# ScalarE normalises the router's rows, statistics without drains, and no loops in the later stages

### What does this kernel compute?

```python
x = x + 0.5 * ffn0(layernorm(x))   # x @ W.T + b + (x @ V_r) @ C.T
x = x + attn0(layernorm(x))        # 16 heads; a router picks the keys that are kept
x = x + 0.5 * ffn0(layernorm(x))
x = x + 0.5 * ffn1(layernorm(x))   # 32 experts, the top 8 of each row weighted, and a shared one
x = x + attn1(layernorm(x))        # 16 heads, low-rank additions to the weights
x = x + 0.5 * ffn1(layernorm(x))

# router of attn0, on its normalised input h
h1 = relu(h @ r_w1.T + r_b1)
scores = sigmoid(sigmoid(h1 @ r_w2.T + r_b2))
# per batch and head the top 102 of 256 positions stay as keys

def layernorm(x):  # over the last axis
    return (x - mean) / sqrt(var + 1e-5)
```

### What does the change do?

In the front, the router's rows are normalised on ScalarE as x * rstd + shift. GpSimd computes shift = -mean * rstd with two more operations per batch. Statistics are written straight into `moments` by `bn_aggr`, without a copy, and semaphores take the place of the drains; the second statistics of a batch come one step later. The router's later stages are one step later on all engines. In ffn0 the loops of TensorE, ScalarE and GpSimd, and in experts those of TensorE, ScalarE, VectorE and the DMA engine's stream, are written out.

```diff
 ffn0, TensorE (ScalarE and GpSimd likewise):
-                    with pe.Fori(1, BATCH // 2 - 1) as two:
-                        for par in range(2):
-                            product_step(pe, two * 2 + par, par)
-                            transpose_step(pe, two * 2 + (par + 2), par)
-                    for b in range(BATCH - 2, BATCH):
+                    for b in range(2, BATCH):
                         product_step(pe, b, b % 2)
+                        if b + 2 < BATCH:
+                            transpose_step(pe, b + 2, b % 2)
...
 front, GpSimd:
-                    def pool_step(t, par, inputs, outputs):
-                        if inputs:
-                            rstds(pool, t * TPB, TPB, t, par, s_first)
-                        if outputs:
-                            rstds(pool, (t - 3) * TPB, TPB, t - 3, 3 - par)
-
-                    for t in range(4):
-                        pool_step(t, t % 2, True, t >= 3)
-                    with pool.Fori(2, BATCH // 2) as two:
-                        for par in range(2):
-                            pool_step(two * 2 + par, par, True, True)
-                    for t in range(BATCH, BATCH + 3):
-                        pool_step(t, t % 2, False, True)
+                    for t in range(BATCH + 4):
+                        if t < BATCH:
+                            rstds(pool, t * TPB, TPB, t, t % 2, s_first)
+                        if t >= 4:
+                            b = t - 4
+                            two = slice(b * TPB, (b + 1) * TPB)
+                            rstds(pool, b * TPB, TPB, b, 2 + b % 2)
+                            pool.wait_ge(s_rstd, b + 1)
+                            nc.gpsimd.tensor_tensor(shift[:, two], moments[:, two, 0], rstd[:, two],
+                                                    ALU.mult).then_inc(s_product, 1)
+                            pool.wait_ge(s_product, b + 1)
+                            nc.gpsimd.tensor_scalar(shift[:, two], shift[:, two], -1.0, None, ALU.mult).then_inc(s_shift, 1)
...
 front, VectorE:
+                    def read_rows(slot, b, done, emptied):
+                        wait(dve, emptied, b)
+                        for i in range(TPB):
+                            last = nc.vector.bn_stats(bnst[:, slot + i, :], X[:, b * TPB + i, :])
+                        last.then_inc(done, 1)
+
+                    def moments_of(slot, b, read, done):
+                        dve.wait_ge(read, b + 1)
+                        for i in range(TPB):
+                            last = nc.vector.bn_aggr(moments[:, b * TPB + i, :], bnst[:, slot + i, :])
+                        last.then_inc(done, 1)
+
                     def dve_step(t, par):
                         if t < BATCH:
-                            stats(dve, t * TPB, TPB, s_first[0])
+                            read_rows(0, t, s_read_in, s_first[0])
+                        if 4 <= t <= BATCH + 3:
+                            dve.wait_ge(s_xup, t - 3)
+                            dve.wait_ge(s_xn, t - 3)
+                            read_rows(TPB, t - 4, s_read_out, s_stat)
+                        if t < BATCH:
+                            moments_of(0, t, s_read_in, s_first[0])
                         if 1 <= t <= BATCH:
                             apply_step(t - 1, 1 - par, 0, s_first[2], s_xnT_ps, s_xn)
+                        if 4 <= t <= BATCH + 3:
+                            moments_of(TPB, t - 4, s_read_out, s_stat)
                         if 3 <= t <= BATCH + 2:
                             b = t - 3
                             dve.wait_ge(s_ffn, b + 1)
                             x2 = X[:, bass.ds(b * TPB, TPB), :]
                             nc.vector.scalar_tensor_tensor(x2, PS[:, FO + 1 - par, 0:SEQ].rearrange("p (t h) -> p t h", t=TPB),
                                                            0.5, x2, ALU.mult, ALU.add).then_inc(s_xup, 1)
-                            stats(dve, b * TPB, TPB)
-                        if 5 <= t:
-                            apply_step(t - 5, 1 - par, TPB, s_rstd, s_rxnT_ps, s_rxn)
...
-                    for t in range(2, BATCH + 5):
+                    for t in range(2, BATCH + 4):
...
 front, TensorE:
-                    for t in range(1, BATCH + 8):
+                    for t in range(1, BATCH + 9):
                         if t - 2 in range(BATCH):
                             product(t - 2)
                         if t - 1 in range(BATCH):
                             transposes(t - 1, 0, F, s_xn, s_xT, s_xnT_ps)
+                        if t - 8 in range(BATCH):
+                            scores(t - 8)
                         if t - 7 in range(BATCH):
-                            scores(t - 7)
+                            hidden(t - 7)
                         if t - 6 in range(BATCH):
-                            hidden(t - 6)
-                        if t - 5 in range(BATCH):
-                            if t - 5 == 0:
+                            if t - 6 == 0:
                                 pe.wait_ge(s_eff, 1)
-                            wait(pe, s_h1, t - 6)
-                            transposes(t - 5, TPB, H, s_rxn, s_rxT, s_rxnT_ps)
+                            wait(pe, s_h1, t - 7)
+                            transposes(t - 6, TPB, H, s_rxn, s_rxT, s_rxnT_ps)
...
 front, ScalarE:
+                    def normalise(b):
+                        act.wait_ge(s_shift, b + 1)
+                        wait(act, s_rxnT_ps, b - 1)
+                        for i in range(TPB):
+                            T = b * TPB + i
+                            last = nc.scalar.activation(xn[:, b % 2, TPB + i, :], X[:, T, :], ACT.Identity,
+                                                        bias=shift[:, T:T + 1], scale=rstd[:, T:T + 1])
+                        last.then_inc(s_rxn, 1)
+
+                    for t in range(1, BATCH + 8):
                         if t - 1 in range(BATCH):
                             copy(t - 1, xT, F, s_xnT_ps, s_ffn, s_xT)
+                        if t - 7 in range(BATCH):
+                            rectify(t - 7)
+                        if t - 5 in range(BATCH):
+                            normalise(t - 5)
                         if t - 6 in range(BATCH):
-                            rectify(t - 6)
-                        if t - 5 in range(BATCH):
-                            copy(t - 5, r_xT, H, s_rxnT_ps, s_h1_ps, s_rxT)
-                        if t == half_rows + 7:
+                            copy(t - 6, r_xT, H, s_rxnT_ps, s_h1_ps, s_rxT)
+                        if t == half_rows + 8:
                             scores_of(0)
...
 experts, the order of steps; run_flat becomes run, for all engines:
-            def run(step, engine):
-                step(0, -1, -2, 0, True, False, False)
-                step(1, 0, -1, 1, True, True, False)
-                with engine.Fori(1, SUPERS // 2 - 1) as two:
-                    for par in range(2):
-                        step(two * 2 + par, two * 2 + (par - 1), two * 2 + (par - 2), par, True, True, True)
-                for n in range(SUPERS - 2, SUPERS):
-                    step(n, n - 1, n - 2, n % 2, True, True, True)
-                step(SUPERS, SUPERS - 1, SUPERS - 2, 0, False, True, True)
-                step(SUPERS + 1, SUPERS, SUPERS - 1, 1, False, False, True)
-
-            def run_flat(step):
+            def run(step):
                 step(0, -1, -2, 0, True, False, False)
                 step(1, 0, -1, 1, True, True, False)
                 for n in range(2, SUPERS):
                     step(n, n - 1, n - 2, n % 2, True, True, True)
...
 experts, the stream that issues DMAs:
-                    for n in range(2):
-                        sp_step(sp, n, n)
-                    with sp.Fori(1, SUPERS // 2) as two:
-                        for par in range(2):
-                            sp_step(sp, two * 2 + par, par)
-                            if turn == 1:
-                                store(sp, two * 2 + (par - 2))
+                    for n in range(SUPERS):
+                        sp_step(sp, n, n % 2)
+                        if turn == 1 and n >= 2:
+                            store(sp, n - 2)
```

More of the change, by code:

```diff
@@ L65, in program @@
         rstd = sb("rstd", [P, TILES])
+        shift = sb("shift", [P, TILES])
         minus_half = sb("minus_half", [P, TPS])
@@ L172, in program @@
         s_rxn = sem("s_rxn")
+        s_read_in = sem("s_read_in")
+        s_read_out = sem("s_read_out")
+        s_product = sem("s_product")
+        s_shift = sem("s_shift")
         s_rxnT_ps = sem("s_rxnT_ps")
@@ L411, in _ @@
                         copy_step(act, b, b)
-                    with act.Fori(1, BATCH // 2) as two:
-                        for par in range(2):
-                            copy_step(act, two * 2 + par, par)
+                    for b in range(2, BATCH):
+                        copy_step(act, b, b % 2)
```

(37 more changed lines are left out.)

### What does the profiler show before the change?

How to read it: one execution, slowest core, us unless ns; L and a number is a source line. 1 busy time by engine, 2 the same in 40 slices (tenths; PEclk the granted TensorE clock), 3 DMA queues, 4 the chain that set the end, 5 groups by cost and what they waited for, 6 DMA issues and landing times. The chain is left out here.

```text
span 1294.4 us, 25652 instructions
## 1 busy us (share of the span) xinstructions
PE 1090.0 (84%) x8748; PEld 539.5 (42%) x8748; DVE 984.9 (76%) x2245; ACT 818.0 (63%) x1297; POOL 523.8 (40%) x657
## 2 busy tenths in 40 slices
PE   6837888888765899999999588888885899999998
PEld 3413444444343344444444244444442344444443
DVE  7885888888755778777888488888883677777775
ACT  1354888888712566666665388888883466666664
POOL 4460021111123566666666101111102466666664
PEclk9866999999967899999999699999997899999999
DMA  6000000000001556666553000000001666666552
GB/s 215 1 6 2 2 2 3 2 3 2 2 1 38 120 110 131 132 132 122 107 103 67 0 2 2 2 2 2 2 2 28 122 118 139 141 140 138 122 123 55
DMA packets 46746, 78.92 MB, mean 61 GB/s; under 512 B 4550, under 2 KB 12172, under 8 KB 46252
## 3 DMA queue, kind: packets, MB, share of 16 engines
q1 hardware_dynamic: 46636, 77.49, 28.3%
HBM read 74.20 MB, written 3.28 MB: 60 GB/s over the span
## 5 line engine op out<-in xcount | busy, mean ns | idle before, releaser
L1015 DVE TENSOR_REDUCE mz<-PS 128x2 f16<-128x512 f32 x512 | 331.0, 691 | 85.7 <-PE PS L777 80.8
L1369 POOL TENSOR_TENSOR stacks<-hid,hid_hi 128x512 f16<-128x512 f32 x256 | 295.5, 1160 | 218.6 <-ACT hid_hi L1263 218.6
L953 ACT ACTIVATE probs<-PS 128x1024 f32<-128x1024 f32 x256 | 261.7, 1022 | 52.5 <-PE PS L769 51.7
L1273 ACT ACTIVATE PS<-PS,m_bg 128x512 f32<-128x512 f32 x256 | 169.1, 660 | 165.6 <-PE PS L1201 165.2
L1309 DVE TENSOR_TENSOR probs<-PS,w_wide 128x512 f32<-128x512 f32 x256 | 176.0, 687 | 106.7 <-ACT PS L1273 92.7
L1314 DVE SCALAR_TENSOR_TENSOR hid<-PS,m_bu,probs 128x512 f32<-128x512 f32 x256 | 192.3, 751 | 11.1
L274 POOL TENSOR_TENSOR var_eps<-moments,epsilon 128x2 f32<-128x2 f32 (+1 forms) x88 | 17.6, 200 | 444.9 <-DVE moments L1053 388.0
L1263 ACT CAST hid_hi<-hid 128x512 f16<-128x512 f32 (+1 forms) x272 | 166.0, 610 | 38.5 <-DVE hid L1314 37.5
L800 PE MATMUL PS<-probs,vp 128*32 128x256 f32 x2048 | 140.0, 392 | 1.9 <-ACT probs L953 1.9
L769 PE MATMUL PS<-stacks 32*128 32x256 f16 x1024 | 101.5, 275 | 27.4 <-ACT probs L953 16.9
L1199 PE MATMUL PS<-x_hi,wg_hi 128*128 128x512 f16 x272 | 105.1, 386 | 4.5 <-DVE probs L1309 4.5
(11 more groups left out here) (171 smaller groups left out, 1747.7 us busy)
## 6 DMA issues: line engine op xcount, KB each, us to landing
w_wide<-w_scratch SPq DMA_DIRECT2D x128, 512.0 KB, 11.4
out_dram<-X SPq DMA_DIRECT2D x8, 256.0 KB, 16.0
w_wide<-wg_dram SPq DMA_DIRECT2D x1, 1088.0 KB, 8.1
w_wide<-wu_dram SPq DMA_DIRECT2D x1, 1088.0 KB, 10.2
w_wide<-wd_dram SPq DMA_DIRECT2D x1, 1088.0 KB, 10.9
w_scratch<-wT SPq DMA_DIRECT2D x16, 64.0 KB, 1.6
X<-x_dram SPq DMA_DIRECT2D x1, 768.0 KB, 5.1
sel<-sel_dram SPq DMA_DIRECT2D x1, 512.0 KB, 4.0
```

The source lines that it names most:

```text
L953: nc.scalar.activation(probs[:, h % 8:h % 8 + 2, :, :], PS[:, 0:2, :].rearrange("p b (t q) -> p b t q", t=TPB), ACT.Exp, scale=SCORE_SCALE ...
L1015: nc.vector.tensor_reduce(mz[:, :, u // 2, lane + ROW_MAX], PS[:, s1_bank(row, u, i), :].rearrange("p (t k) -> p t k", t=TPB), AX.X, ALU.m ...
L1273: nc.scalar.activation(gate_shared if k == 0 else gate, gate, ACT.Silu, bias=m_bg[0:m, e:e + 1], scale=1.0 / WS).then_inc(s_silu, 1)
L1369: nc.gpsimd.tensor_tensor(hid_lo[:, r, :], hid[:, r, :], hid_hi[:, r, :], ALU.subtract).then_inc(s_hlo, 1)
```

### How long did it take before?

| what | value |
|---|---|
| time, median of 3 | 1298.07 us (1296.7 to 1298.93) |
| the profiled execution | 1296.22 us, its span 1294.4 us |
| busy: TensorE, VectorE | 1090.0 us (84%), 984.9 us (76%) |
| busy: ScalarE, GpSimd | 818.0 us (63%), 523.8 us (40%) |
| granted TensorE clock, mean | 0.941 |
| instructions | 25652 |

### What was expected?

VectorE was taken to bound the front, with TensorE and GpSimd taking over after the change. Savings of 6.7 us in the front, 0.5 in the feed-forward and about 1 in the experts made 8: 1298.1 - 8 = 1290 us, range 1284 to 1297.

### Faster or slower?

New time over old: 0.9847, so faster.

The kernel with the change took 1279.13 us (median of 4, 1277.84 to 1280.7), the kernel before 1298.5 us beside it (median of 4). The ratio is 0.9847, with a 95% interval of 0.982 to 0.9873: about 20 us faster. The forecast was 1290 us with 1284 to 1297 as its range.

A forecast was written before the change was run, and what follows sets the result against it.

The forecast's parts named there:

- 6.7 us for the front: Front: about 12 full steps save 9.5 us in all, less 1.8 us and 1 us given back, leaving 6.7 us.
- the limits that take over: Front's full step: TensorE at about 2.75 us and GpSimd at about 2.8 us would set steps of 2.9 us.
- That VectorE set the pace of the front: Front before the change: VectorE bounds each full step, 3.69 us with hardly a gap.
- That its own work would fall to 2.3 to 2.5 us: Front: VectorE's step keeps about 2.3 to 2.5 us without the router's normalisation, both copies and the drains around them.
- That some goes back: Front: a router pipeline one step longer costs 1.8 us, ScalarE's normalisation in the tail about 1 us more.
- VectorE's early start on the first half: Front's end: VectorE starts the first half's top-k early, but then waits for the second half's scores; no size given.
- That the front ends sooner by what the second half's scores gain: Front's end: the front finishes earlier by as much as those scores come earlier, 6.7 us.
- the loops as all that changes behind the front: Behind the front: straight code gives perhaps 0.5 us in the feed-forward and about 1 us over both experts' stages.
- its rival: Slower case, chance 0.09: GpSimd's chain and the tail eat the front's gain, fetching costs about 2 us per experts' stage; 1302 us.

### Why was the prediction wrong?

**Main cause.** The new statistics of the front, without drains and copies, made most of the gain, some 14 of about 20 us. With them beside the written-out loops, and the router's normalisation still on VectorE, the kernel took 0.985 of its time, with the whole change 0.9847; with the normalisation on ScalarE and the old statistics 0.9956, with the written-out loops alone 0.9961. The new statistics are worth about 0.9961 - 0.985 = 1.1% or 14 us beyond the loops, and in the profiles the front ended 14.5 us sooner with them (94.44 to 79.91 us). The move to ScalarE gave nothing that can be measured.

The prediction added up 6.7 us for the front and 1.5 us for the loops behind it. The profiles have 10.1 us and 8.3 us. Two of its steps failed: the limits that take over in the front, and the worth of what lies behind the front.

**That VectorE set the pace of the front** was right: 3.69 us per step without a gap. **That its own work would fall to 2.3 to 2.5 us** without the router's normalisation, the copies and the drains was too high: in the changed kernel it is 2.38 - 0.38 = 2.00 us. With 0.60 us for the normalisation and 0.34 us for the copies, the forecast left only 0.25 to 0.45 us for the drains. Taking out drains and copies alone, with both normalisations still on VectorE, already brought the step to 2.39 us. The sum of that step, by start times: the four statistics and their moments take 0.78 + 0.15 + 0.16 = 1.09 us in place of two times 0.99; the update 0.30 in place of 0.51 us; the normalisations 0.49 + 0.51 in place of 0.51 + 0.69 us. That is 0.89 + 0.21 + 0.20 = 1.30 us, without moving anything. The middle of the old step, from VectorE's timeline of the kernel before (it begins at 33.13 and ends at 36.82 us):

```profile
34.12 0.60 DVE L520 TENSOR_SCALAR xn<-X,moments,rstd 128x128 f32<-128x128 f32 x2
34.63 0.42 DVE L534 SCALAR_TENSOR_TENSOR X<-PS,X 128x256 f32<-128x256 f32 x1
35.14 0.49 DVE L263 BATCH_NORM_STATS2 bnst<-X 128x6 f32<-128x128 f32 x2
```

Each copy held 0.11 us from its start to the next (36.02 to 36.13 us), so most of the 1.30 us lies with the drains and the order of the work; no run took out one without the other. Four statistics of 0.28 us each take 0.78 us to the next operation when no drain stands between them. The Trainium skill's page "VectorE: DVE Perf Modes" says, in "The DRAIN you can't avoid", that a flush follows every operation, and that a next operation that is not held starts earlier. The trace agrees with the earlier start, about 0.195 us apart for statistics of 0.28 us. The same page of the Trainium skill says, in "Rules for kernel authors", to minimise the count of operations and not the semaphores. Here the two copies that went were worth 0.22 us of a step, and most of the gain came where semaphores took the place of explicit drains and the order changed.

**The first step that failed: the limits that take over,** forecast at 2.75 us for TensorE and 2.8 us for GpSimd, hence steps of 2.9 us and 0.8 us saved in each. TensorE ran a full step in 2.38 us and set the pace; 1.31 us were saved. Its 2.75 us were added up from the end of the front, where a batch of the router takes 1.8 us only because each link waits for the one before it. The router's transposes were counted in both terms, and the feed-forward's in neither. Interleaved with the other half of the work, the router's part takes 1.45 us (scores at 31.48, hidden at 32.11, transposes from 32.66 to 32.93). GpSimd's step was 2.46 and 2.54 us in the steps shown, not 2.8, and a little slower than TensorE's without holding it up.

**That some goes back** was right, the size too small: 1.8 + 1 us were forecast. About 12 steps of 1.31 us would be 15.7 us, but the front ended 10.1 us sooner. That the front came within 3.4 us of its forecast is luck: the steps gained more and the tail lost more than was said. The tail took 2.19 us per batch in place of 1.80, since ScalarE's normalisation stands ahead of its copy, and then 2.76 us, when the granted clock fell to 1.2 GHz at 53.5 us; before, the whole tail ran at 2.4 GHz. Without the move to ScalarE the tail ran at 1.80 us per batch with full clock, and the front ended 3.9 us sooner still. In all five profiled kernels with the normalisation on ScalarE the clock fell within the tail; in the three without it the tail ran at full clock. Before it fell TensorE had waited about 0.5 us in each batch (0.18 and 0.33 us). That these waits are the cause is argued, not shown: in the kernel before the clock was at 0.5 too in full steps (from about 48.4 to 55.1 us), and in the same front with the later loops written out it stayed at 1.00 from 46 to 70 us.

VectorE's early start on the first half was lost in a wait of 9.67 us, as forecast. That the front ends sooner by what the second half's scores gain was 1.4 us short. They came 8.8 us sooner, but before they had not been what VectorE waited for: ready at 72.93 us, they were taken up at 74.34 us, behind VectorE's own work. ScalarE's and VectorE's timelines of the kernel before:

```profile
72.46 0.47 ACT L671 ACTIVATE z<-PS,r_b 128x256 f32<-128x256 f32 x1 [0.79 <-PE PS L633]
```

```profile
74.02 0.75 DVE L566 MAX8 top<-z 128x8 f32<-128x256 f32 x2
```

**The second step that failed: the loops as all that changes behind the front,** forecast at 0.5 us in the feed-forward and 1 us in the experts. Inside the experts' stages the forecast came near, 0.6 to 0.8 us each, and the 2 us of fetching that its rival charged straight code there did not show. The kernel with written-out loops alone was faster by 1.8 to 8.3 us all the same, and written out behind the new front the loops took the time from 0.9935 to 0.9847, about 11 us. Of the 8.3 us in the profiles 4.1 lie in attention(0), which the change doesn't touch, and 3.3 in the two stretches up to the experts' first updates; the experts' stages hold 1.4, and attention(1) took 0.6 back. The feed-forward's own stage was as long as before to 0.2 us. With the experts' loops put back the kernel took 0.9889; with the feed-forward's put back as well it is the new front alone at 0.9935, though the feed-forward's stage itself differed by only 1.05 us in the profiles. Why straight code gave more than its stages show stays open.

**What the sum left out: the clock of a stage that isn't touched.** Attention(0) was 4.1 us shorter in the profile after. These stretches, of the kernel before and after, show it (last three numbers: granted clock, DMA share, GB/s):

```profile
93.99:366.70 272.71, 221.92 (x2752) 111.83 (x2752) 206.33 (x416) 202.16 (x288) 46.94 (x74) 0.93 0.01 2
```

```profile
83.86:352.49 268.63, 217.41 (x2752) 110.50 (x2752) 206.21 (x417) 202.02 (x288) 46.80 (x74) 0.96 0.01 2
```

The same work of VectorE, ScalarE and GpSimd, and 0.96 of the full clock in place of 0.93. Over eight profiled kernels the stage's length follows the mean clock: 272.4 to 273.1 us at 0.93 (four kernels), 270.5 to 270.8 us at 0.94 (three), 268.6 us at 0.96 (one). No run sets the clock by itself, so that it is the cause is argued from this. Neither the new front alone (273.09 us) nor the loops alone (270.57 us) give the 4.1 us; they come and go with when the clock rises and falls in an execution. The Trainium skill's page "TensorE: Matmul & The Clock Gate", Part 1, says that the slow clock is the default and that activity releases it; the trace agrees, with 0.50 behind the 18.5 us in which TensorE idles while the largest scores are looked for.

The product of front alone and loops alone is 0.9935 x 0.9961 = 0.990 (0.987 to 0.993 by their intervals), the whole change 0.985 (0.982 to 0.9873). These barely meet, so whether the two parts help each other stays open too.

### What carries over to other kernels?

Read how long an engine will take in a pipelined step from a stretch in which that engine is full, not from a tail in which every link waits for the one before; and count each of its operations once. Between short operations, look first at drains and at copies that only move a result: interleaving independent data with semaphores gave here what moving 0.6 us of work to another engine didn't. A loss or gain in a stage whose code is the same can come with the clock, so compare the granted clock there before giving it to the change. Before work is put on an engine with room, look where it stands in that engine's order at the end of the stage, since a tail that is a chain pays for it in full.

### What did the runs show of the hardware?

- VectorE took 0.78 us for four statistics of 128 x 128, each 0.28 us long: about 0.195 us from start to start when nothing is drained between them.
- A stage of some 270 us, with the same code and the same work of the other engines, took 268.63 us at a mean granted clock of 0.96 and 272.4 to 273.1 us at 0.93.
- With 16.3 us of matmuls that nothing reads behind TensorE's work the granted clock rose from 0.50 to 1.00. It was 1.00 still at 83.8 us, 2.4 us after their end, and 0.50 from 83.9 us on, when the next stage had just begun.
- A group of 512 rows in the first experts' stage took about 0.2 us longer in the loop than written out (36.65 and 36.45 us).
